# A two-layer token tower with two selective scans: the scan stages' projection in split operands, gates kept in DRAM, and the softplus sum on GpSimd

## The chip, the core and the metric

The kernel runs on one core of a Trainium2 chip. The metric is the device time of one execution in microseconds (us). Three executions of the kernel before gave 3532.77, 3534.84 and 3537.10 us; the median is 3534.84.

## What is computed

The tower takes 2 x 1024 token ids and runs two layers over 2048 tokens of width 1024, all in fp32. The change touches the second layer (and renames some semaphores of the first), whose mixer is this, with the sum around it:

```python
h = h + L1_attn(layernorm(h)); h = h + L1_ffn(layernorm(h))

proj = hidden_states @ W_in.T                      # 1024 -> 4096
u, gate = jnp.split(proj, 2, axis=-1)              # 2048 channels each
u = silu(causal_conv4(u) + conv_b)
dt, Bm, Cm = split(u @ Wx.T, [64, 80])             # each then RMS-normalised
delta = softplus(dt @ Wdt.T + dt_bias)
def step(state, (d_t, B_t, C_t, u_t)):             # 16 states per channel
    dA = exp(d_t[..., None] * A)
    state = dA * state + (d_t * u_t)[..., None] * B_t[:, None, :]
    y_t = einsum('bdn,bn->bd', state, C_t)
y = (ys + u * D_param) * silu(gate)
return y @ W_out.T
```

L1_ffn is a product with a 1024 x 1024 ternary matrix with scales.

## The kernel before

The first layer (`layer0`) ends at about 637 us of the span. The second (`layer1`) treats the tokens as four **units** of 512; units 0 and 1 are the halves of the first sequence, units 2 and 3 those of the second. The 2048 channels are 16 **tiles** of 128. Products are written as `matmul(out, stationary, moving)`. A product of plain fp32 operands shows as two MATMUL records of 512 columns. Where it is written with split operands (a tensor rounded to fp32r and the rest that the rounding left), three products high x high, low x high, high x low stand for one, each one record.

1. **First projection** (unit 0, 666 to 848 us). A loop over the 16 tiles. SyncE loads 512 KB of `W_in` for the u half and 512 KB for the gate half into `ring` (`w_u`, `w_g`, L977 to L981), ScalarE copies each to `wh` (`high_weights`, L1497), VectorE subtracts for `wl` (`low_weights`, L1757), and TensorE makes 2 x 24 split products from them and from `xh`, `xl` (L1206). ScalarE writes SiLU of the gate to `sg`, which holds all 16 tiles in SBUF (L1482).
2. **Scan stages**, one per unit. For each tile j: GpSimd multiplies delta and u (L1171), then makes the four blocks `dBu` of four states each (L1179), two of them in flight, adds pairs of `g` for four of the eight pairs of states (`fold`, L1164), and multiplies the finished y of tile j-1 by its gate (`gated`, L1158). ScalarE makes exp(delta x A) for 16 states in PSUM (L1589) and the softplus of tile j+1 in four steps (`softplus`, L1440): Relu to `delta`, Abs, Exp and Ln, the last of which goes to the PSUM bank DL. VectorE runs 16 scans (L1817), the product with C for each pair of states (L1835), `finish_y` for tile j-1 after the fourth scan (L1739), and `make_delta` after the eighth (L1734): it adds the Ln in PSUM to the Relu part. TensorE sums the products over the states with an identity (L1342).
3. In the scan stages of units 0, 1 and 2, TensorE also projects the **next** unit, tile j-1 during tile j: 16 fp32 products from `ring` and the transposed activations `xT` (`project_step`, L1219), placed by `PROJECT_AT` as 8 ahead of the first y sum and 2 ahead of each of four others, then the convolution as 4 products with diagonal tap matrices (L1206). Tile 15 of the next unit has its 16 products and its convolution after the scan's end. In units 0 to 2 most tiles are inside a hardware loop of two tiles per pass; the first and last ones are unrolled (`tiles`, L953).
4. After the scans of units 0, 1 and 3 come the output product, the sum with the residual, layernorm and the ternary product (split operands, L1369). There the rows of unit K+2 are normalised and transposed as well: the banks are copied to `xT` by ScalarE (`transposed`, L1433), which TensorE awaits before it transposes the ffn's input. Unit 2 (`LATE`) skips this part: its output and ternary products are spread over the scan of unit 3 (`late_step`, L1284), whose weights pass through six half-row buffers (`HALVES`).

SyncE issues all of these transfers in program order, and an issue that waits holds up all behind it. What a tile waits for is counted by semaphores: a wait on `s_y` or `s_yt` is one for GpSimd's gate product or VectorE's `finish_y`.

The line that sums the softplus, and the two that project, are:

```python
tt_(delta[:, par, :], ps[:, DL, :], delta[:, par, :], ALU.add).then_inc(s_delta, 1)          # L1734, VectorE

ins = nc.tensor.matmul(ps[:, bank, :], ring[:, slot, P * k:P * k + P], xT[:, k, :],          # L1219, TensorE
                       start=(k == 0), stop=(k == KT - 1))
```

## Time and profile before

| what | value |
|---|---|
| three runs, median (lowest to highest) | 3534.84 us (3532.77 to 3537.10) |
| the profiled execution, its own time | 3536.26 us |
| its span | 3534.4 us |
| TensorE busy | 3113.0 us (88%) |
| VectorE busy | 2568.9 us (73%) |
| GpSimd busy | 1805.7 us (51%) |
| ScalarE busy | 1567.1 us (44%) |
| DMA | 278.74 MB, 79 GB/s mean |

The span is that of the traced instructions; 1.9 us of the execution lie around it. The shares are means over stages that differ: VectorE works next to nothing but the scan stages at full, TensorE is near full in nearly all.

### The profile page before, as it was taken

The page shows a single profiled execution, that of the slowest core. Times are in us where ns is not written, and L with a number is a line of the kernel's source. Part 1 is how long each engine was busy: PE and PEld are TensorE (multiplying, and loading weights), DVE is VectorE, ACT ScalarE, POOL GpSimd, SP SyncE. Part 2 cuts the span into 40 slices and gives each one's busy share as a digit, 9 for nine tenths or more (in the row PEclk, how much of TensorE's full clock was granted, in tenths as well). Part 3 has the DMA queues.
Part 4 walks back from the last instruction along what each step waited for, and adds up shares of the span by engine and source line. Part 5 has one row for each costly group of instructions (what it writes and reads, how often), then busy time and mean ns, then how long its engine had stood idle before and what let it go on. Part 6 is the DMA issues. An engine that isn't in the chain of part 4 may idle for free.

```text
span 3534.4 us, 30197 instructions
## 1 busy us (share of the span) xinstructions
PE 3113.0 (88%) x8668; PEld 1612.7 (46%) x8668; DVE 2568.9 (73%) x2715; ACT 1567.1 (44%) x2778; POOL 1805.7 (51%) x758
## 2 busy tenths in 40 slices
PE   3699999698799999988999999889999978778787
PEld 1344444486344444763444447634444433333275
DVE  2555553343899996459999964599999499999834
ACT  2232331243566664235666642356666343444321
POOL 6133120000688884008888840088888287877600
PEclk9799999899899999988999999889999989899898
DMA  8323410222011112440111124201111134334251
GB/s 221 64 60 84 83 24 24 89 97 88 16 46 46 46 46 84 153 140 25 46 46 43 42 91 152 84 25 46 46 49 47 65 102 132 101 127 138 75 187 71
DMA packets 112289, 278.74 MB, mean 79 GB/s; under 512 B 12678, under 2 KB 28608, under 8 KB 112064
## 3 DMA queue, kind: packets, MB, share of 16 engines
q1 hardware_dynamic: 102976, 244.00, 20.6%
q0 software_dynamic: 9216, 33.56, 4.9%
q8 instruction: 47, 0.77, 0.1%
q14 instruction: 50, 0.41, 0.0%
HBM read 239.76 MB, written 37.75 MB: 79 GB/s over the span
## 4 chain that ended last, share of the span: by engine, by line
PE 33%; DVE 28%; ACT 9%; issue 8%; POOL 1%; ACTq 1%; DVEq 1%; DMA 0%; POOLq 0%; SPq 0%
DVE l_ps L1817 19%; PE l_ps L1369 11%; PE l_ps L1206 11%; DVE l_g L1835 7%; PE l_ps L1342 4%; PE l_ps L1219 3%; PE l_ps L1296 3%; ACT l_ps L1589 2%; ACT L1490 1%; POOL l_dBu L1179 1%; ACT l_s L1444 1%; ACT l_spl L1446 1%; ACT l_taps L1456 1%; PE l_ps L1200 1%; ACT l_u L1490 1%
## 5 line engine op out<-in xcount | busy, mean ns | idle before, releaser
L1179 POOL TENSOR_TENSOR l_dBu<-l_s,l_rep 128x2048 f32<-128x2048 f32 x256 | 1160.4, 4534 | 58.5 <-DVE l_ps L1817 58.1
L1342 PE MATMUL l_ps<-l_g,l_ident 128*128 128x512 f32 x1536 | 790.0, 640 | 171.7 <-DVE l_g L1835 170.0
L1589 ACT ACTIVATE l_ps<-l_s,l_cols 128x512 f32<-128x512 f32 x1024 | 676.6, 683 | 438.2 <-DVE l_g L1835 405.9
L1219 PE MATMUL l_ps<-l_xT,l_ring 128*128 128x512 f32 x1536 | 701.2, 595 | 3.4 <-ACT l_u L1490 3.4
L1835 DVE TENSOR_TENSOR l_g<-l_ps,l_rep 128x1024 f32<-128x1024 f32 x512 | 625.4, 1221 | 27.8
L1817 DVE TENSOR_TENSOR_SCAN l_ps<-l_ps,l_state,l_dBu 128x512 f32<-128x512 f32 x512 | 630.5, 1275 | 4.9 <-ACT l_ps L1589 4.3
L1817 DVE TENSOR_TENSOR_SCAN l_ps<-l_ps,l_dBu 128x512 f32<-128x512 f32 x512 | 598.4, 1214 | 0.2
L1342 PEld LDWEIGHTS l_ps<-l_g,l_ident 128*128 128x128 f32 x1536 | 300.2, 202 | 607.0 <-issue 387.7
L1219 PEld LDWEIGHTS l_ps<-l_xT,l_ring 128*128 128x128 f32 x1536 | 287.9, 190 | 384.4 <-issue 382.2
L1171 POOL TENSOR_TENSOR l_s<-l_s,l_u 128x512 f32<-128x512 f32 x64 | 81.7, 1276 | 728.1 <-DVE l_rep L1789 728.1
L1164 POOL TENSOR_TENSOR l_g<-l_g 128x512 f32<-128x512 f32 x256 | 325.1, 1270 | 51.6 <-DVE l_g L1835 41.5
L362 PE MATMUL l_ps<-l_w_base,l_xTb 128*128 128x512 f32 x512 | 229.2, 599 | 0.0
L1158 POOL TENSOR_TENSOR l_u<-l_u,l_sg (+1 forms) x64 | 81.4, 1273 | 247.6 <-DVE l_u L1739 247.6
L289 POOL DMA_INDIRECT l_H<-in_tok_W,l_idx x64 | 91.1, 1423 | 222.0 <-DMA l_H<-in_tok_W,l_idx 126.5
L1743 DVE TENSOR_TENSOR l_wl<-l_ring,l_wh 128x1024 fp32r<-128x1024 f32 x56 | 68.5, 1225 | 164.0 <-ACT l_wh L1500 98.0
L1863 DVE TENSOR_TENSOR l_yl<-l_yr,l_yh 128x512 fp32r<-128x512 f32 x48 | 33.2, 692 | 198.9 <-ACT l_wh L1632 198.9
L1206 PE MATMUL l_ps<-l_up,l_taps 128*128 128x512 f32 x384 | 172.7, 592 | 0.0
L1574 ACT ACTIVATE l_state<-l_ps 128x2 f32 (+1 forms) x256 | 43.0, 169 | 286.9 <-DVE l_g L1835 282.1
L362 PEld LDWEIGHTS l_ps<-l_w_base,l_xTb 128*128 128x128 f32 x512 | 97.4, 193 | 119.9 <-issue 119.9
L1369 PE MATMUL l_ps<-l_wh,l_yh 128*128 128x512 f32 x384 | 120.1, 394 | 10.7 <-DVE l_wl L1743 10.7
L1296 PE MATMUL l_ps<-l_ring,l_xT 128*128 128x512 f32 x256 | 120.6, 598 | 2.0 <-issue 1.5
L1369 PE MATMUL l_ps<-l_wl,l_yh 128*128 128x512 f32 x384 | 118.8, 391 | 0.0
(221 smaller groups left out, 3922.6 us busy)
## 6 DMA issues: line engine op xcount, KB each, us to landing
l_ring<-in_w_in SPq DMA_DIRECT2D x128, 512.0 KB, 3.5
l_w_out_rows<-in_w_out SPq DMA_DIRECT2D x48, 512.0 KB, 3.7
...
```

Source lines behind the costliest of these rows:

```text
L289: nc.gpsimd.indirect_dma_start(out=H[:, c % 2, tt, :], out_offset=None, in_=a["tok_W"], in_offset=bass.IndirectOffsetOnAxis(ap=idx[:, c * ...
L362: nc.tensor.matmul(out, xTb[:, k, P * tt:P * tt + P], w_base[:, k, cols_], start=(k == 0), stop=False)
L1164: nc.gpsimd.tensor_tensor(g[:, p % 4, 0, :], g[:, p % 4, 0, :], g[:, p % 4, 1, :], ALU.add)\
L1179: nc.gpsimd.tensor_tensor(dBu[:, q % 2, :, :], du[:, par, :].unsqueeze(1).to_broadcast([P, 4, BANK]), rep[:, 4 * q:4 * q + 4, :], ALU.mult ...
L1206: ins = nc.tensor.matmul(out_, lhsT, rhs, start=(n == 0), stop=(n == len(parts) - 1))
L1219: ins = nc.tensor.matmul(ps[:, bank, :], ring[:, slot, P * k:P * k + P], xT[:, k, :], start=(k == 0), stop=(k == KT - 1))
L1296: nc.tensor.matmul(ps[:, UB + h, :], rows_, halves[q % HALVES], start=(i in (0, DT)), stop=False).then_inc(s_step, 1)
L1342: ins = nc.tensor.matmul(ps[:, YB, :], ident[:], g[:, p % 4, n, :], start=(at_ == 0 and n == 0), stop=(at_ == 7))
L1369: ins = nc.tensor.matmul(ps[:, 2 * t + h, :], l, w[r][:, BANK * h:BANK * h + BANK], start=(first and n == 0), stop=(last and n == 2))
L1589: nc.scalar.activation(ps[:, HB + n % 4, :], delta[:, par, :], ACT.Exp, scale=column(j, A_0 + n))\
L1817: nc.vector.tensor_tensor_scan(ps[:, HB + n % 4, :], ps[:, HB + n % 4, :], dBu[:, (n // 4) % 2, n % 4, :], init, ALU.mult, ALU.add)\
L1835: tt_(g[:, p % 4, :, :], h2, rep[:, NS + 2 * p:NS + 2 * p + 2, :], ALU.mult).then_inc(s_g, 1)
```

## The change

Four things change in the second layer.

- **Split weights in DRAM, split projection.** During the first projection SyncE also stores both parts of each weight tile (`wh`, `wl`) to a DRAM tensor `w_in_split`, 2 x 512 KB per half tile. In the scan stages `w_u` and `w_g` load both parts (1 MB each) into `ws`, and `project_step` makes three split products instead of one fp32 product. The activations of the next unit are kept as `Th` (ScalarE's copy) and `Tl` (VectorE's rest, 8 instructions `low_tiles` ahead of the scan of unit 0 and in the parts between scans of units 0 and 1); TensorE awaits `Tl` where it awaited `xT`. ScalarE may round the next weight tile only when the store of the last has landed.
- **Gates through DRAM.** `sg` is gone. ScalarE writes the gate of a tile to one of two buffers, SyncE stores it (`keep_gate`) and loads it a stage later (`gate_load`) to one of two buffers that GpSimd reads.
- **Softplus sum on GpSimd.** For tiles 1 to 15 ScalarE's Ln stays in SBUF (`spl`) and GpSimd adds it to `delta` after its third block of `dBu`; the first tile of a unit keeps `make_delta`.
- `HALVES` goes from 6 to 8, in `ring`, which is 4 rows now; in the first layer four semaphores become one.

The diff, cut to its core (hunks of `layer0`, declarations and loop bookkeeping left out):

```diff
-DELTA_AT = 3
+DELTA_AFTER = 2
-HALVES = 6
+HALVES = 8
...
-        sg = sb("l1_sg", [P, DT, BANK])
-        xT = sb("l1_xT", [P, KT, BANK])
+        sg_new = sb("l1_sg_new", [P, 2, BANK])
+        sg_old = sb("l1_sg_old", [P, 2, BANK])
+        xT = sb("l1_xT", [P, 2 * KT, BANK])
-        ring = sb("l1_ring", [P, 2, HID])
+        ring = sb("l1_ring", [P, 4, HID])
+        Th = at("Th", 0, [P, KT, BANK], FR, base=xT_at)
+        Tl = at("Tl", 16 * KB, [P, KT, BANK], FR, base=xT_at)
+        ws = at("w_in_parts", 0, [P, 2, 2, HID], FR, base=ring_at)
...
# SyncE
             def w_u(K, i):
-                sp.dma_start(ring[:, 0, :], slice3(a["w_in"], i)).then_inc(s_winu, 16)
+                sp.dma_start(ws[:, 0, :, :].bitcast(FP), parts_of(i)).then_inc(s_winu, 16)
...
+            def keep_parts(i, slot):
+                for part, w in enumerate((wh, wl)):
+                    sp.dma_start(ws_dram[bass.ds(i + DT * slot, 1), :, part, :].rearrange("a p n -> p (a n)"),
+                                 w[:, slot, :].bitcast(FP)).then_inc(s_wst[slot], 16)
+            def keep_gate(K, i, par):
+                sp.wait_ge(s_sg, K * DT + i + 2)
+                sp.dma_start(slice3(sg_dram, K * DT + i), sg_new[:, par, :]).then_inc(s_sgs[par], 16)
+            def gate_load(K, j, par):
+                sp.dma_start(sg_old[:, par, :], slice3(sg_dram, K * DT + j)).then_inc(s_sgl[par], 16)
+            def project_0_transfers(i, par, more):
+                for slot in range(2):
+                    sp.wait_ge(s_wl[slot], i + 1)
+                    if more:
+                        w_raw(i + 1, slot)
+                    keep_parts(i, slot)
+                    if slot == 0 and not (isinstance(i, int) and i == 0):
+                        keep_gate(0, i - 1, 1 - par)
...
                 def tile_transfers(j, par, half, early, last, K=K, more=more):
+                    if more and early >= 2:
+                        keep_gate(K + 1, j - 2, par)
                     if early >= 1:
                         sp.wait_ge(s_y, m)
                         sp.dma_start(slice3(y_dram, m - 1), tile(u, j - 1)).then_inc(s_ys[1 - par], 16)
+                        if not last:
+                            gate_load(K, j + 1, 1 - par)
...
+                if K == LATE:
+                    keep_gate(K + 1, DT - 1, 1)
...
# GpSimd
                 def gated(j, par, half, K=K):
+                    pool.wait_ge(s_sgl[par], (half + (K * (DT // 2) + 1)) * 16)
                     pool.wait_ge(s_yt, K * DT + j + 2)
-                    nc.gpsimd.tensor_tensor(tile(u, j), tile(u, j), tile(sg, j), ALU.mult).then_inc(s_y, 1)
+                    apart(pool, s_apart_pool)
+                    nc.gpsimd.tensor_tensor(tile(u, j), tile(u, j), sg_old[:, par, :], ALU.mult).then_inc(s_y, 1)
...
+                        if q == DELTA_AFTER and last is not True:
+                            pool.wait_ge(s_spl, m + 2)
+                            nc.gpsimd.tensor_tensor(delta[:, 1 - par, :], spl[:], delta[:, 1 - par, :], ALU.add)\
+                                .then_inc(s_delta, 1)
...
# TensorE
-                ins = nc.tensor.matmul(ps[:, bank, :], ring[:, slot, P * k:P * k + P], xT[:, k, :],
-                                       start=(k == 0), stop=(k == KT - 1))
+                for n, (part, x) in enumerate(((0, Th), (0, Tl), (1, Th))):
+                    ins = nc.tensor.matmul(ps[:, bank, :], ws[:, slot, part, P * k:P * k + P], x[:, k, :],
+                                           start=(k == 0 and n == 0), stop=(k == KT - 1 and n == 2))
...
             pe.wait_ge(s_xT, 16)
+            pe.wait_ge(s_Tl, 8)
...
                     pe.wait_ge(s_xT, 2 * x0 + 8)
+                    pe.wait_ge(s_Tl, 8 * (K + 2))
...
# ScalarE
-                    nc.scalar.activation(ps[:, DL, :], spl[:], ACT.Ln, bias=1.0).then_inc(s_spl, 1)
+                    nc.scalar.activation(ps[:, DL, :] if isinstance(j, int) and j == 0 else spl[:], spl[:], ACT.Ln, bias=1.0).then_inc(s_spl, 1)
...
             def high_weights(i, slot):
                 act.wait_ge((s_winu, s_wing)[slot], 16 * i + 16)
+                if not (isinstance(i, int) and i == 0):
+                    act.wait_ge(s_wst[slot], 32 * i)
...
# VectorE
             project_norm(1, 4)
+            low_tiles(8, range(4), Tl, Th, s_Tl)
             normalise_dt_b_c(0)
...
-                        if p == DELTA_AT and not last:
-                            make_delta(K, j + 1, 1 - par)
...
                 for t in range(4):
+                    if t == 2 and K + 2 < UNITS:
+                        low_tiles(x0 - 8, range(4), Tl, Th, s_Tl)
```

The instructions of GpSimd for tile 1 of unit 0 (unrolled; `l_s` is `delta` and `du`, which share a buffer), before:

```order
L1171 TENSOR_TENSOR l_s<-l_s,l_u 128x512
L1164 TENSOR_TENSOR l_g<-l_g 128x512
L1179 TENSOR_TENSOR l_dBu<-l_s,l_rep 128x2048
L1164 TENSOR_TENSOR l_g<-l_g 128x512
L1179 TENSOR_TENSOR l_dBu<-l_s,l_rep 128x2048
L1158 TENSOR_TENSOR l_u<-l_u,l_sg 128x512
L1164 TENSOR_TENSOR l_g<-l_g 128x512
L1179 TENSOR_TENSOR l_dBu<-l_s,l_rep 128x2048
L1164 TENSOR_TENSOR l_g<-l_g 128x512
L1179 TENSOR_TENSOR l_dBu<-l_s,l_rep 128x2048
```

and with the change, where the third line from the end is the added sum:

```order
L1228 TENSOR_TENSOR l_s<-l_s,l_u 128x512
L1221 TENSOR_TENSOR l_g<-l_g 128x512
L1236 TENSOR_TENSOR l_dBu<-l_s,l_rep 128x2048
L1221 TENSOR_TENSOR l_g<-l_g 128x512
L1236 TENSOR_TENSOR l_dBu<-l_s,l_rep 128x2048
L1215 TENSOR_TENSOR l_u<-l_u,l_sg_old 128x512
L1221 TENSOR_TENSOR l_g<-l_g 128x512
L1236 TENSOR_TENSOR l_dBu<-l_s,l_rep 128x2048
L1242 TENSOR_TENSOR l_s<-l_spl,l_s 128x512
L1221 TENSOR_TENSOR l_g<-l_g 128x512
L1236 TENSOR_TENSOR l_dBu<-l_s,l_rep 128x2048
```

One more instruction of the fold's shape stands between the third `dBu` and the fold that follows it, so the fourth `dBu` and all of the next tile come behind it.

The DMA issues of SyncE from the end of unit 2's scan, before:

```order
L1076 DMA gated_y<-l_u 128x512
L1081 DMA l_w_x<-in_w_x 128x1792
L1083 DMA l_w_dt<-in_w_dt 64x128
L1033 DMA l_xT<-gated_y 128x16x128
L1040 DMA l_xT<-residual 128x1024
L1026 DMA l_ring<-in_w_out 128x512 x4
L1026 DMA l_late_half_3122<-in_w_out 128x512
```

and with the change:

```order
L1126 DMA gated_y<-l_u 128x512
L1005 DMA gates<-l_sg_new 128x512 x2
L1135 DMA l_w_x<-in_w_x 128x1792
L1137 DMA l_w_dt<-in_w_dt 64x128
L1081 DMA l_xT<-gated_y 128x16x128
L1088 DMA l_xT<-residual 128x1024
L1074 DMA l_ring<-in_w_out 128x512 x8
```

The load of `w_x` stood right behind the last y store; now the stores of two gates stand ahead of it, the second of them that of tile 15 of the next unit.

VectorE between unit 0's output product and its ternary product, before:

```order
L1887 TENSOR_SCALAR l_ring<-l_H,l_mv,l_rstd 128x1024 x2
L1743 TENSOR_TENSOR l_xl<-l_ps,l_xh 128x4x128 x2
L1887 TENSOR_SCALAR l_ring<-l_H,l_mv,l_rstd 128x1024
L1743 TENSOR_TENSOR l_xl<-l_ps,l_xh 128x4x128 x2
L1887 TENSOR_SCALAR l_ring<-l_H,l_mv,l_rstd 128x1024
L1743 TENSOR_TENSOR l_xl<-l_ps,l_xh 128x4x128 x4
```

and with the change:

```order
L1959 TENSOR_SCALAR l_ring<-l_H,l_mv,l_rstd 128x1024 x2
L1814 TENSOR_TENSOR l_Tl<-l_ps,l_Th 128x4x128 x8
L1814 TENSOR_TENSOR l_xl<-l_ps,l_xh 128x4x128 x2
L1959 TENSOR_SCALAR l_ring<-l_H,l_mv,l_rstd 128x1024
L1814 TENSOR_TENSOR l_xl<-l_ps,l_xh 128x4x128 x2
L1959 TENSOR_SCALAR l_ring<-l_H,l_mv,l_rstd 128x1024
L1814 TENSOR_TENSOR l_xl<-l_ps,l_xh 128x4x128 x4
```

The eight instructions that make `Tl` stand ahead of the first split of the ffn's input.

## Rows read from the trace of the kernel before

**Rows 1.** Busy time by stretch: engines' busy us (x instructions), clock, DMA share, GB/s
```profile
core 0: us, PE busy (x) PEld busy (x) DVE busy (x) ACT busy (x) POOL busy (x), PEclk, DMA share, GB/s
700.00:800.00 100.00, 100.00 (x443) 82.84 (x442) 41.64 (x45) 41.22 (x67) 0.00 (x0) 1.00 0.30 98
1100.00:1200.00 100.00, 99.62 (x228) 42.27 (x227) 99.27 (x90) 64.45 (x126) 88.96 (x35) 1.00 0.13 42
3000.00:3200.00 200.00, 156.85 (x320) 63.32 (x318) 189.74 (x168) 84.50 (x134) 156.47 (x63) 0.89 0.34 108
```

**Rows 2.** Timeline of VectorE, one looped tile of unit 0: start us, duration us, line
```profile
1119.86 0.72 DVE L1739 SCALAR_TENSOR_TENSOR l_u<-l_u,l_cols,l_ps 128x512 f32 x1
...
1125.17 2.34 DVE L1817 TENSOR_TENSOR_SCAN l_ps<-l_ps,l_dBu 128x512 f32<-128x512 f32 x2
1127.42 0.67 DVE L1734 TENSOR_TENSOR l_s<-l_ps,l_s 128x512 f32<-128x512 f32 x1
...
1129.13 2.34 DVE L1817 TENSOR_TENSOR_SCAN l_ps<-l_ps,l_dBu 128x512 f32<-128x512 f32 x2
...
1132.65 2.34 DVE L1817 TENSOR_TENSOR_SCAN l_ps<-l_ps,l_dBu 128x512 f32<-128x512 f32 x2
...
1143.18 2.34 DVE L1817 TENSOR_TENSOR_SCAN l_ps<-l_ps,l_dBu 128x512 f32<-128x512 f32 x2
...
1148.94 0.72 DVE L1739 SCALAR_TENSOR_TENSOR l_u<-l_u,l_cols,l_ps 128x512 f32 x1
```

**Rows 3.** Timeline of TensorE at the end of unit 0's scan
```profile
1380.64 13.97 PE L1219 MATMUL l_ps<-l_xT,l_ring 128*128 128x512 f32 x32 [0.89 <-ACT l_u L1490]
```

**Rows 4.** Timeline of GpSimd over the tile of rows 2
```profile
1120.75 1.28 POOL L1158 TENSOR_TENSOR l_u<-l_u,l_sg  x1 [3.21 <-DVE l_u L1739]
...
1136.10 4.53 POOL L1179 TENSOR_TENSOR l_dBu<-l_s,l_rep 128x2048 f32<-128x2048 f32 x1
```

**Rows 5.** Timeline of SyncE's DMA issues, two passes of the first projection
```profile
704.45 0.33 SPq L978 DMA_DIRECT2D l_ring<-in_w_in  x1
...
715.32 0.33 SPq L978 DMA_DIRECT2D l_ring<-in_w_in  x1
```

**Rows 6.** Busy time of two short stretches, columns as in rows 1
```profile
1470.00:1480.00 10.00, 10.00 (x46) 8.29 (x45) 3.65 (x4) 2.04 (x3) 0.00 (x0) 1.00 0.98 345
1680.00:1690.00 10.00, 8.87 (x21) 3.71 (x20) 9.69 (x9) 3.31 (x6) 8.86 (x4) 1.00 0.15 52
```

**Rows 7.** Timeline of VectorE in the last unit's scan
```profile
3103.68 2.46 DVE L1817 TENSOR_TENSOR_SCAN l_ps<-l_ps,l_state,l_dBu 128x512 f32<-128x512 f32 x2
...
3107.77 2.46 DVE L1817 TENSOR_TENSOR_SCAN l_ps<-l_ps,l_state,l_dBu 128x512 f32<-128x512 f32 x2
...
3111.47 2.46 DVE L1817 TENSOR_TENSOR_SCAN l_ps<-l_ps,l_state,l_dBu 128x512 f32<-128x512 f32 x2
```

**Rows 8.** Timeline of ScalarE after unit 2's scan: start us, us
```profile
2786.53 0.60 ACT L1482 ACTIVATE l_sg<-l_ps 128x512 f32<-128x512 f32 x1 [6.18 <-PE l_ps L1219]
2789.96 0.69 ACT L1490 ACTIVATE l_u<-l_ps,l_cols 128x512 f32<-128x512 f32 x1 [2.84 <-PE l_ps L1206]
```

**Rows 9.** DMA issues in 2770:2800 (issues, KB each, median us to landing)
```profile
l_w_x<-in_w_x SPq DMA_DIRECT2D x1, 896.0 KB, 5.0
```

**Rows 10.** VectorE's groups in 660:675: the split of the first unit's activations
```profile
L1743 DVE TENSOR_TENSOR l_xl<-l_ps,l_xh 128x512 fp32r<-128x512 f32 x8 | 4.9, 678 | 0.0
```

**Rows 11.** Timeline of the engines ahead of unit 0's scan
```profile
862.17 0.81 DVE L1703 TENSOR_SCALAR l_s<-l_s,l_mv,l_rstd 128x1024 f32<-128x1024 f32 x1 [0.60 <-ACT l_rstd L1431]
...
865.05 0.60 ACT L1436 ACTIVATE l_xT<-l_ps 128x512 f32<-128x512 f32 x1 [0.26 <-PE l_ps L1200]
```

**Rows 12.** Timeline of VectorE between unit 0's output product and ternary product
```profile
1511.16 1.53 DVE L1887 TENSOR_SCALAR l_ring<-l_H,l_mv,l_rstd 128x1024 f32<-128x1024 f32 x2
```

**Rows 13.** The same stretch of TensorE
```profile
1514.35 3.60 PE L1200 MATMUL l_ps<-l_ident,l_ring 128*128 128x128 f32 x16 [1.03 <-ACT l_xT L1436]
```

**Rows 14.** Timeline of ScalarE, the rounding of a weight tile in the first projection
```profile
712.84 1.06 ACT L1500 ACTIVATE l_wh<-l_ring 128x1024 fp32r<-128x1024 f32 x1
```

144 lines of the change are left out of this document (84 added, 60 removed).

## The prediction

> **What bounds the kernel now.** I read the busy time by stretch first. The span's total (TensorE 88%, VectorE 73%) mixes stages; the stretches separate them [rows 1]. In the first projection TensorE is busy 100 us in 100 and VectorE 42: TensorE sets the time. In a scan of units 0 to 2 both look full, VectorE 99.27% and TensorE 99.62%, so the next view has to say which sets the pace. In unit 3, which projects nothing, VectorE is busy 95% and TensorE 78%, at a granted clock of 0.89.
>
> The timeline of VectorE then gives one tile: `finish_y` starts at 1119.86 and again at 1148.94, a period of 29.08 us [rows 2], and VectorE's own instructions fill it. TensorE's share of that tile is about 29.0 us by the stretch. A tile has 66 records (32 project, 24 sum y, 8 convolve, 2 make dt), and 32 of them in a row take 13.97 us [rows 3], so 0.436 each or 28.8 us together. So a gain on VectorE alone would soon meet TensorE, and a gain on TensorE alone would meet VectorE at once. The change takes from both. The third engine, GpSimd, is busy 89% [rows 1]; it waits 3.2 us for `finish_y` ahead of each gate product [rows 4]. That is the room for what it is given.
>
> **The change, part by part.** The sum is made against the profiled execution's own 3536.3 us, 1.4 above the median of the runs.
>
> *Softplus sum off VectorE, units 0 to 2.* The pair of scans with `make_delta` behind it starts at 1125.17 and the next pair at 1129.13: 3.96 us. The next interval without it is 3.52 [rows 2]. So it costs 0.44 us of VectorE's stream and not its own 0.67, as its start and end overlap its neighbours. It leaves 15 tiles in each of three units: 45 x 0.44 = **-19.8 us**, if nothing else takes the pace.
>
> TensorE has to follow to 28.64 us a tile. A pass of the first projection is 48 split products, and its first issues are 10.87 us apart (704.45 to 715.32) [rows 5]: 0.226 each. Sixteen fp32 products take 13.97, the 48 split products that replace them 10.87, so TensorE's tile shrinks by 3.1 us to about 25.7, 90% of the new period. A stretch in which it was busy 88.7% had clock 1.00 [rows 6].
>
> GpSimd has to follow too. From `finish_y` to the gate product are 0.89 us, from there to the end of the next tile's first `dBu` 19.88 (1120.75 to 1136.10 + 4.53) [rows 4], and from the scan that uses that block to the next `finish_y` 5.76 (1143.18 to 1148.94) [rows 2]. That loop is 26.5 us now. The added sum has the gate product's shape, 1.28 us; with 0.15 for its waits, my estimate from the spaces between its instructions, the loop is 28.0 against a tile of 28.64. It fits with 0.7 us. The two 1 MB loads, the gate's store and its load make 2.6 MB a tile where 1.3 went at 42 GB/s and a DMA share of 0.13 [rows 1]: some 0.27, hidden.
>
> *Unit 3.* There the pair with the sum takes 4.09 us (3103.68 to 3107.77), the next 3.70 [rows 7]: 0.39 x 15 = 5.9. VectorE idles 5% of that stretch for others, so not all of it arrives. I take **-5**, between 0 and -9 (the upper end if the two more half-row buffers also take away waits).
>
> *Tails of the scans.* Tile 15 of the next unit is projected behind the scan, on the path: 13.97 us after unit 0 [rows 3], 10.87 with split operands. Units 0 and 1: 2 x 3.1 = **-6.2**.
>
> *Tail of unit 2.* The same 3.1 us are saved, but the load of `w_x` now stands behind the store of the last gate. Before, that gate was written by 2787.13 and the last u by 2790.65, where the `W_x` product could start [rows 8]. Three us earlier the gate is ready at 2784.0. The load takes 5.0 us from issue [rows 9], the gate's 0.26 MB ahead of it some 0.8 at the highest rate shown, 345 GB/s [rows 6], and 0.4 for the issues: 2790.2. Gain **-0.5**, between -3.1 (the load lands in time) and +1.
>
> *Split of the activations.* Eight VectorE instructions make a `Tl`, 4.9 us for eight of this shape [rows 10]. Ahead of unit 0's scan VectorE is free from 862.98 and its last input is there at 865.65 [rows 11]: six pieces, then two, end at 867.9. The `W_x` product, which needed only ScalarE's copy, waits for that: **+2.3**. Between unit 0's output and ternary products VectorE is free from 1512.69 [rows 12] and the eight end at 1517.6; TensorE started its next transposes at 1514.35 [rows 13]: +3.3, and the same after unit 1: **+6.6**. Bounds: 0 if TensorE's wait is made up for in the layernorm's own chain, +14 if all three times 4.9 lie on the path.
>
> *First projection.* A pass loads 1.05 MB in 10.87 us. Now it also stores 2.10 MB of parts and 0.26 MB of gates: 3.41 MB, or 313 GB/s. At 98 GB/s the DMA share was 0.30 [rows 1], 327 GB/s if scaled to full; the highest stretch moved 345 [rows 6]. So a pass wants 9.9 to 10.4 us of the DMA engines, 91 to 96% of what it has. ScalarE rounds into a slot 8.39 us after SyncE issued that slot's transfers (704.45 to 712.84) [rows 5, 14]; a slot's load and stores are 1.57 MB, 4.6 to 4.8 us, and the short transfer's landing time comes on top. Both fit, barely. I take **+1**; bounds 0 and +24 (1.5 us in each of 16 passes).
>
> Costed at nothing: the gate's detour in a scan stage (its load is issued a whole tile ahead of its use, 29 us), the first layer's semaphores.
>
> Sum: -19.8 - 5 - 6.2 - 0.5 + 2.3 + 6.6 + 1 = -21.6; 3536.3 - 21.6 = 3514.7, or 3513.3 as a median.
>
> A rule against the change: the Trainium skill's page "TensorE: Matmul & The Clock Gate", section "HAM oscillation — how this bites in real kernels", says that a TensorE that pauses between bursts is throttled again and starts the next burst at half clock. By it the scans of units 0 to 2 would lose what they gain, which is the third rival's 3533; by the row at 88.7% and clock 1.00 they don't.
>
> **The rivals.**
>
> *GpSimd becomes the bound (0.12).* If the added sum with its semaphores costs over 0.7 us more than taken, GpSimd's loop sets the tile. For it: three engines then lie within 10% of the period, and its `dBu` is in turn held by the scans. Against: the 3.2 us wait that it has. The tile stays near 29.1, the scans give nothing: 3513 + 20 = 3533, no change.
>
> *The DMA engines set the first projection (0.13), slower.* The place is the wait of ScalarE for the stores of the parts. It decides from 10.87 us on. What it must eat is 21.6 us, 1.35 a pass; for slower than before by more than the band below, a pass of over 12.7 us, which is 3.41 MB at under 269 GB/s. Nothing here shows a stretch of stores at that weight; a mixed one in a scan did 323 (42 over 0.13) [rows 1], but such a ratio of small numbers is rough. At 250 GB/s a pass takes 13.6: 16 x 2.8 = 44, about 3557.
>
> *TensorE's clock (0.05), slower.* With 10% gaps it may be granted less, as in unit 3 at 78% busy and 0.89 [rows 1]. 25.7 us of work at 0.89 fill 28.9: the scans' gain is gone, 3533. At 0.86 the tile is 30.0, 45 x 0.9 above today: 3574. For it, unit 3; against, the 88.7% row.
>
> *It gives less than said (0.1).* The tails and `Tl` cancel, and the scans follow halfway, since a y sum that waits for VectorE's last product is not helped by TensorE's room: about 3525.
>
> **How the numbers follow.** The forecast has 0.60, with its own range 3504 to 3524. The range over all reaches from 3502 to 3541, where the GpSimd case and a mild DMA case lie inside. A change of 0.2% (7 us) is about what a measurement of this kernel can tell from none. Faster by more, below 3528: the forecast, the lesser gain and a little of the others, 0.71. Within: GpSimd, mild DMA, 0.15. Slower: 0.14.
>
> **What would show it.** `finish_y` in unit 0's loop every 28.6 us, VectorE still at 99% and TensorE near 90% with clock 1.00; GpSimd waits about 1.5 us ahead of the gate product instead of 3.2. SyncE's first issue of a pass every 10.87 us, DMA share above 0.9 there. The tail of tile 15 in 10.9 us. The `W_x` product 2.3 us later after its last copy, the transposes 3.3 later. It is wrong if a tile stays at 29.1, if ScalarE in the first projection waits for a store, or if the clock in the scans of units 0 to 2 is below 0.95.

## The result

The changed kernel took 3517.72 us (median of 6 runs, 3514.09 to 3519.78), the kernel before 3533.81 (6 runs). The ratio is 0.9949, 95% interval 0.9937 to 0.9960: 16.1 us less, inside the range of the prediction and 4.4 us above its forecast.

The page of the changed kernel, its span, the engines and the memory traffic:

```profile
span 3517.9 us, 32142 instructions
...
PE 2999.9 (85%) x9436; PEld 1753.0 (50%) x9436; DVE 2559.5 (73%) x2679; ACT 1567.6 (45%) x2778; POOL 1883.3 (54%) x818
...
HBM read 306.87 MB, written 88.08 MB: 112 GB/s over the span
```

TensorE is busy 113 us less than before, VectorE 9 us less, GpSimd 78 us more. DMA moved 396.26 MB instead of 278.74.

Busy time by stretch, columns as in [rows 1]:

```profile
core 0: us, PE busy (x) PEld busy (x) DVE busy (x) ACT busy (x) POOL busy (x), PEclk, DMA share, GB/s
720.00:800.00 80.00, 80.00 (x354) 66.27 (x353) 33.61 (x36) 31.51 (x50) 0.00 (x0) 1.00 0.90 317
1100.00:1200.00 100.00, 91.68 (x285) 52.29 (x284) 99.13 (x88) 66.36 (x130) 94.49 (x40) 1.00 0.27 95
3000.00:3200.00 200.00, 153.26 (x315) 62.63 (x314) 190.10 (x164) 83.50 (x132) 165.74 (x70) 0.89 0.36 114
```

In the first projection the DMA share went from 0.30 to 0.90 and TensorE is still busy without a gap. In unit 0's scan VectorE is as full as before, TensorE fell from 99.6 to 91.7 us in 100 at clock 1.00, GpSimd rose from 89.0 to 94.5. Unit 3 looks as it did, DVE 190 of 200, clock 0.89.

The timeline of VectorE for one looped tile of unit 0, to be held against [rows 2]:

```profile
1121.53 0.72 DVE L1810 SCALAR_TENSOR_TENSOR l_u<-l_u,l_cols,l_ps 128x512 f32 x1
...
1126.84 2.34 DVE L1889 TENSOR_TENSOR_SCAN l_ps<-l_ps,l_dBu 128x512 f32<-128x512 f32 x2
...
1130.35 2.33 DVE L1889 TENSOR_TENSOR_SCAN l_ps<-l_ps,l_dBu 128x512 f32<-128x512 f32 x2
...
1133.86 2.34 DVE L1889 TENSOR_TENSOR_SCAN l_ps<-l_ps,l_dBu 128x512 f32<-128x512 f32 x2
...
1150.15 0.72 DVE L1810 SCALAR_TENSOR_TENSOR l_u<-l_u,l_cols,l_ps 128x512 f32 x1
```

The period is 28.62 us (1121.53 to 1150.15), 0.46 less than 29.08, and two pairs of scans are 3.51 apart everywhere, as the 3.96 of the sum is gone. GpSimd over the same tile, against [rows 4]:

```profile
1122.43 1.29 POOL L1215 TENSOR_TENSOR l_u<-l_u,l_sg_old 128x512 f32 x1 [1.56 <-issue]
...
1129.48 1.27 POOL L1242 TENSOR_TENSOR l_s<-l_spl,l_s 128x512 f32<-128x512 f32 x1
...
1151.14 1.30 POOL L1215 TENSOR_TENSOR l_u<-l_u,l_sg_old 128x512 f32 x1 [1.69 <-issue]
```

It now waits 1.6 us ahead of the gate product, where it waited 3.2; the row names no releaser, but the product starts 0.18 us behind the end of `finish_y` (1122.25). The sum itself takes 1.27. The tail of tile 15 on TensorE, against [rows 3], first and last of its rows:

```profile
1378.48 0.47 PE L1281 MATMUL l_ps<-l_Th,l_w_in_parts 128*128 128x512 f32 x1 [0.89 <-ACT l_u L1554]
...
1389.46 2.74 PE L1267 MATMUL l_ps<-l_up,l_taps 128*128 128x512 f32 x6
```

48 split products in 10.98 us (1378.48 to 1389.46) stand where the 32 records took 13.97.

Adding up the stages tells where the 16 us went. Each number is the distance between two starts in the timelines: ScalarE's first and last rounding of a weight tile in the first projection, and VectorE's first and last `finish_y` of each unit. "Sum alone" and "combined" are experiments below, each from its own profiled execution.

| stage | before | changed | difference | forecast | sum alone | combined |
|---|---|---|---|---|---|---|
| to the first rounding | 663.08 | 664.59 | +1.51 | 0 | 663.72 | 662.66 |
| first projection | 174.08 | 174.00 | -0.08 | +1 | 175.50 | 174.19 |
| to unit 0's first | 107.13 | 109.85 | +2.72 | +2.3 | 108.01 | 107.21 |
| scan of unit 0 | 435.50 | 429.20 | -6.30 | -6.6 | 429.68 | 430.28 |
| to unit 1 | 254.00 | 254.01 | +0.01 | +0.2 | 253.58 | 252.37 |
| scan of unit 1 | 449.85 | 443.67 | -6.18 | -6.6 | 444.28 | 443.63 |
| to unit 2 | 252.57 | 252.19 | -0.38 | +0.2 | 251.51 | 251.32 |
| scan of unit 2 | 435.46 | 429.14 | -6.32 | -6.6 | 429.67 | 429.15 |
| to unit 3 | 99.04 | 98.94 | -0.10 | -0.5 | 98.16 | 95.76 |
| scan of unit 3 | 485.88 | 484.65 | -1.23 | -5 | 484.75 | 481.82 |
| to the end | 177.81 | 177.71 | -0.10 | 0 | 178.44 | 177.81 |
| span | 3534.4 | 3517.9 | -16.5 | -21.6 | 3517.3 | 3506.2 |

The sum alone had its first projection at 175.50 here and at 174.11 in its second profiled execution. The first stage is all of layer 0. It lay between 658.25 and 664.59 us in the profiled executions of the kernels below, without order by kernel, so its +1.5 is no effect of the change, and stages are compared from the first rounding on: 2871.3 us before, 2853.3 changed, 18.0 less. Unit 3's term missed, and in the tail of unit 2 a right total hides a step that the forecast lacked.

**Ahead of unit 0's scan.** The `W_x` product waits for the splits of `Tl`, as forecast. TensorE before and changed:

```profile
865.70 15.71 PE L1206 MATMUL l_ps<-l_u,l_w_x 128*112 128x512 f32 x32 [0.69 <-ACT l_xT L1436]
```

```profile
869.31 16.38 PE L1267 MATMUL l_ps<-l_u,l_w_x 128*112 128x512 f32 x32 [2.86 <-issue]
```

The wait grew by 2.17 us (2.3 forecast). The product itself took 0.67 more, at a mean granted clock of 0.85 instead of 0.89; in the profiled executions of all kernels it lies between 15.5 and 16.6 us, so that part is not the change's own.

**Unit 3.** Its tiles come in cycles of four. Before they took 31.18, 33.08, 31.72 and 33.91 us, now 30.80, 33.51, 31.82 and 33.52. Two gave the 0.39 us of the sum, one grew by 0.1. The one of 33.08 grew by 0.43: it holds the layernorm step of the late work, a VectorE tensor_scalar of 128x1024 from SBUF to SBUF (L1807, now L1879). GpSimd and VectorE there before:

```profile
3049.86 4.52 POOL L1179 TENSOR_TENSOR l_dBu<-l_s,l_rep 128x2048 f32<-128x2048 f32 x1 [0.95 <-DVE l_ps L1817]
```

```profile
3053.39 1.54 DVE L1807 TENSOR_SCALAR l_xT<-l_xT,l_mv,l_rstd 128x1024 f32<-128x1024 f32 x1
```

and changed:

```profile
3033.86 4.51 POOL L1236 TENSOR_TENSOR l_dBu<-l_s,l_rep 128x2048 f32<-128x2048 f32 x1
```

```profile
3036.48 2.44 DVE L1879 TENSOR_SCALAR l_xT<-l_xT,l_mv,l_rstd 128x1024 f32<-128x1024 f32 x1
```

The instruction took 1.54 us and now 2.44. Its end lies 0.55 us behind the end of the `dBu` block on GpSimd in both: 3049.86 + 4.52 = 3054.38 and 3054.93; 3033.86 + 4.51 = 3038.37 and 3038.92. The same shape takes 0.81 where GpSimd is idle [rows 11]. So it seems to stand until GpSimd's instruction ends, and the added sum has shifted GpSimd so that it ends later; experiments 1, 5 and 8 test this.

**Tail of unit 2.** TensorE's row of the `W_x` product, and the busy time of two stretches of it:

```profile
2774.97 15.68 PE L1267 MATMUL l_ps<-l_u,l_w_x 128*112 128x512 f32 x32 [2.89 <-DMA l_w_x<-in_w_x]
```

```profile
2775.00:2779.70 4.70, 4.70 (x7) 1.82 (x8) 0.00 (x0) 0.00 (x0) 0.00 (x0) 0.64 1.10 345
2779.80:2790.00 10.20, 10.20 (x25) 4.21 (x24) 0.00 (x0) 0.00 (x0) 0.00 (x0) 1.00 0.60 221
```

It waited 2.89 us for `w_x`, as the forecast had it. Then TensorE ran its first 4.7 us at a granted clock of 0.64 (a mean of its two levels, 1.2 and 2.4 GHz), and the product took 15.68 us where 32 such records took 13.96 before.

### The profile page after: what moved, and what is told of

Same layout as the page of the kernel before. It is cut to its first block, busy times and chain, and to the rows that moved or that the text cites. A ratio compares the mean times of both kernels' runs of the same rounds, so it can differ in the third digit from the quotient of the medians.

```text
span 3517.9 us, 32142 instructions
## 1 busy us (share of the span) xinstructions
PE 2999.9 (85%) x9436; PEld 1753.0 (50%) x9436; DVE 2559.5 (73%) x2679; ACT 1567.6 (45%) x2778; POOL 1883.3 (54%) x818
## 2 busy tenths in 40 slices
DMA packets 139943, 396.26 MB, mean 113 GB/s; under 512 B 15750, under 2 KB 31680, under 8 KB 127424
## 4 chain that ended last, share of the span: by engine, by line
PE 35%; DVE 26%; issue 9%; ACT 8%; POOL 2%; DMA 1%; ACTq 0%; DVEq 0%; POOLq 0%; SPq 0%
DVE l_ps L1889 18%; PE l_ps L1267 12%; PE l_ps L1432 11%; DVE l_g L1905 6%; PE l_ps L1405 6%; PE l_ps L1359 3%; PE l_ps L1281 2%; ACT l_ps L1660 1%; POOL l_dBu L1236 1%; ACT L1554 1%; ACT l_s L1508 1%; ACT l_taps L1520 1%; ACT l_spl L1510 1%; PE l_ps L1261 1%; ACT l_u L1554 1%
## 5 line engine op out<-in xcount | busy, mean ns | idle before, releaser
L1905 DVE TENSOR_TENSOR l_g<-l_ps,l_rep 128x1024 f32<-128x1024 f32 x512 | 626.3, 1223 | 32.3 <-DVE l_ps L1889 0.9
L1281 PE MATMUL l_ps<-l_Th,l_w_in_parts 128*128 128x512 f32 x1536 | 593.5, 443 | 4.3 <-ACT l_u L1554 4.3
L1281 PEld LDWEIGHTS l_ps<-l_Th,l_w_in_parts 128*128 128x128 f32 x1536 | 289.3, 188 | 140.6 <-issue 71.2
L1281 PE MATMUL l_ps<-l_Tl,l_w_in_parts 128*128 128x512 f32 x768 | 301.0, 392 | 0.0
L1215 POOL TENSOR_TENSOR l_u<-l_u,l_sg_old 128x512 f32 (+1 forms) x64 | 82.5, 1289 | 196.3 <-issue 136.9
L1359 PE MATMUL l_ps<-l_ring,l_xT 128*128 128x512 f32 x384 | 179.4, 602 | 3.0 <-issue 1.5
L1281 PEld LDWEIGHTS l_ps<-l_Tl,l_w_in_parts 128*128 128x128 f32 x768 | 145.1, 189 | 66.2 <-issue 43.6
```

The costliest lines, as they stand in the source:

```text
L1281: ins = nc.tensor.matmul(ps[:, bank, :], ws[:, slot, part, P * k:P * k + P], x[:, k, :], start=(k == 0 and n == 0), stop=(k == KT - 1 and ...
L1359: nc.tensor.matmul(ps[:, UB + h, :], rows_, halves[q % HALVES], start=(i in (0, DT)), stop=False).then_inc(s_step, 1)
L1905: tt_(g[:, p % 4, :, :], h2, rep[:, NS + 2 * p:NS + 2 * p + 2, :], ALU.mult).then_inc(s_g, 1)
```

## The experiments

**1. The sum back on VectorE**, in the changed kernel.

```diff
-                            nc.gpsimd.tensor_tensor(delta[:, 1 - par, :], spl[:], delta[:, 1 - par, :], ALU.add)\
-                                .then_inc(s_delta, 1)
...
-                    nc.scalar.activation(ps[:, DL, :] if isinstance(j, int) and j == 0 else spl[:], spl[:], ACT.Ln, bias=1.0).then_inc(s_spl, 1)
+                    nc.scalar.activation(ps[:, DL, :], spl[:], ACT.Ln, bias=1.0).then_inc(s_spl, 1)
...
+                        if p == 3 and not last:
+                            make_delta(K, j + 1, 1 - par)
```

> The changed kernel with the softplus sum back on VectorE (Ln to PSUM, the sum behind the eighth scan); split projection and gates through DRAM stay. Theory (VectorE sets the pace of the scans): looped tiles of units 0 and 2 return from 28.63 to 29.08 us, TensorE drops to about 89% busy, scans of units 0 to 2 get 19 to 20 us longer, GpSimd waits about 3.2 us ahead of the gate product; time about 3537, ratio to the kernel before 0.999 to 1.001. In unit 3 the tile with the layernorm step, which grew from 33.08 to 33.51, should fall to about 33.1, if its growth was the tensor_scalar of VectorE held until GpSimd's dBu product ended (1.53 to 2.44 us), since GpSimd is then earlier by 1.3 us. Rival (the split projection bought the shorter tile): tiles stay at 28.6 and the time at 3518.

Measured: 3538.10 us, ratio 1.0005 (0.9995 to 1.0015). The looped tiles of units 0 and 2 are back at 29.08, those of unit 1 at 30.02; the three scans 436.5, 449.0 and 435.2 us. The layernorm tile of unit 3 is back at 33.09, with GpSimd and VectorE as follows:

```profile
3045.59 4.52 POOL L1236 TENSOR_TENSOR l_dBu<-l_s,l_rep 128x2048 f32<-128x2048 f32 x1 [0.89 <-DVE l_ps L1885]
```

```profile
3049.12 1.54 DVE L1875 TENSOR_SCALAR l_xT<-l_xT,l_mv,l_rstd 128x1024 f32<-128x1024 f32 x1
```

The end is again 0.55 us behind GpSimd's (3050.11 and 3050.66), the instruction 1.54. So the whole gain of the change hangs on the sum, and its shift of GpSimd made the layernorm step slower. One thing stays: the last tile of units 0 and 2, where `finish_y` waits for TensorE, takes 26.51 us as in the changed kernel and not 26.85, which is the projection's doing.

**2. The sum alone on GpSimd**, in the kernel before.

```diff
+                        if q == 2 and last is not True:
+                            pool.wait_ge(s_spl, m + 2)
+                            nc.gpsimd.tensor_tensor(delta[:, 1 - par, :], spl[:], delta[:, 1 - par, :], ALU.add)\
+                                .then_inc(s_delta, 1)
...
-                    nc.scalar.activation(ps[:, DL, :], spl[:], ACT.Ln, bias=1.0).then_inc(s_spl, 1)
+                    nc.scalar.activation(ps[:, DL, :] if isinstance(j, int) and j == 0 else spl[:], spl[:], ACT.Ln, bias=1.0).then_inc(s_spl, 1)
...
-                        if p == DELTA_AT and not last:
-                            make_delta(K, j + 1, 1 - par)
```

> The kernel before with the softplus sum alone moved to GpSimd, projection in fp32 and gates in SBUF as before. Theory (TensorE is next with 66 records of 0.436 us, 28.8 us a tile): looped tiles of unit 0 between 28.7 and 28.9 us with TensorE 99 to 100% busy, time 3520 to 3526, ratio 0.996 to 0.998. Rival A (TensorE's records can be packed to 0.4275 us, 28.2 us a tile, so it doesn't bind): tiles 28.63 as in the changed kernel, time 3518 to 3520, and the split projection is worth only the tails, which its Tl splits eat. Rival B (a full TensorE delays y sums): tiles stay at 29.08, time 3533.

Measured: 3511.31 us, ratio 0.9930 (0.9914 to 0.9947). The busy time of a stretch in unit 0 and the two `finish_y` in it:

```profile
1100.00:1200.00 100.00, 100.00 (x231) 43.16 (x230) 99.14 (x88) 64.99 (x128) 93.90 (x40) 1.00 0.14 46
```

```profile
1120.32 0.72 DVE L1743 SCALAR_TENSOR_TENSOR l_u<-l_u,l_cols,l_ps 128x512 f32 x1
...
1148.94 0.72 DVE L1743 SCALAR_TENSOR_TENSOR l_u<-l_u,l_cols,l_ps 128x512 f32 x1
```

TensorE is busy 100 us in 100 and VectorE's period is 28.62 all the same (one tile near the end of the loop takes 28.81). TensorE keeps up with 32 fp32 records, and its busy share does not tell how much room is left: it was 99.6% with tiles of 29.08 as well. Rival A was right that TensorE doesn't bind; its 0.4275 us a record isn't shown. The last tile of units 0 and 2 takes 26.84 us here, as in the kernel before.

**3. Both once more, side by side**, since the first timings (0.9949 and 0.9930) had overlapping intervals.

> The changed kernel once more, beside the kernel with the sum alone. From the first rounding of a weight tile in the first projection to the end of the span it took 2853.3 us and the one with the sum alone 2853.6, while layer 0, which both share, varied by 6 us between runs. Theory (the sum on GpSimd is all of the gain; split projection and gates through DRAM give 0): both have the same ratio within their intervals, about 0.994. Rival (the sum alone is faster, as the first timing had it, 0.993 against 0.9949): they differ by 0.002.

> As above: ratio 0.994, equal to the changed kernel's within the intervals; the rival expects 0.9925 to 0.993.

Measured: changed 0.9946 (0.9933 to 0.9958), sum alone 0.9942 (0.9929 to 0.9955). From the first rounding to the end: changed 2853.3 and 2853.7, sum alone 2853.6 and 2850.6. The two cannot be told apart by their times; split projection, gates through DRAM and the two more half-row buffers together give nothing that shows, and at most cost 3 us. What each of the three does alone wasn't measured.

**4. No Tl.** The second of the three split products takes `Th` in place of `Tl`. The number of products stays; the kernel leaves out the low part of the next unit's activations and counts high x high twice, so its result is not the right one.

```diff
-                for n, (part, x) in enumerate(((0, Th), (0, Tl), (1, Th))):
+                for n, (part, x) in enumerate(((0, Th), (0, Th), (1, Th))):
...
-            pe.wait_ge(s_Tl, 8)
...
-                    pe.wait_ge(s_Tl, 8 * (K + 2))
...
-            low_tiles(8, range(4), Tl, Th, s_Tl)
...
-                    if t == 2 and K + 2 < UNITS:
-                        low_tiles(x0 - 8, range(4), Tl, Th, s_Tl)
```

> The changed kernel without the instructions that make Tl and without the waits for it; the projection's second product takes Th in place of Tl, so the low part of the activations is left out. Theory (the Tl splits lie on the path at three places): the W_x product of unit 0 starts 2.2 to 3 us earlier after the last copy, the transposes between output and ternary product 3.3 earlier in units 0 and 1; time 8 to 10 us less than the changed kernel, about 3509, ratio 0.992 to 0.993. Rival (the layernorm chain behind makes up for it): less than 4 us.

Measured: 3508.72 us, ratio 0.9919 (0.9903 to 0.9936); 2843.6 from the first rounding, 9.7 less than changed. The stages: 106.97 to unit 0's first `finish_y` (-2.9), 250.62 and 248.85 between scans (-3.4, -3.3). That is all the splits of `Tl` and no more, but for the `W_x` product ahead of unit 0's scan, which took 0.4 us less by its clock. The place between the two products in the changed kernel, VectorE and then TensorE, against [rows 12, 13]:

```profile
1506.21 1.53 DVE L1959 TENSOR_SCALAR l_ring<-l_H,l_mv,l_rstd 128x1024 f32<-128x1024 f32 x2
1507.65 4.87 DVE L1814 TENSOR_TENSOR l_Tl<-l_ps,l_Th 128x512 fp32r<-128x512 f32 x8
```

```profile
1512.62 3.53 PE L1261 MATMUL l_ps<-l_ident,l_ring 128*128 128x128 f32 x16 [4.25 <-issue]
```

The eight splits start when VectorE is through with the second row block and end at 1512.52; TensorE's transposes start at 1512.62.

**5. A second instruction on GpSimd**, of the sum's shape.

```diff
-                            nc.gpsimd.tensor_tensor(delta[:, 1 - par, :], spl[:], delta[:, 1 - par, :], ALU.add)\
-                                .then_inc(s_delta, 1)
+                            nc.gpsimd.tensor_tensor(delta[:, 1 - par, :], spl[:], delta[:, 1 - par, :], ALU.add)
+                            nc.gpsimd.tensor_tensor(spl[:], spl[:], spl[:], ALU.add).then_inc(s_delta, 1)
```

The signal that `delta` is ready comes after the second instruction now.

> The changed kernel with a second GpSimd instruction of 128x512 behind the sum (it doubles spl, which nobody reads after). Theory of the prediction (GpSimd's loop of gate product, dBu blocks and scans is 28.0 us long): 1.28 us more make it 29.2 to 29.3, looped tiles of unit 0 29.2, scans of units 0 to 2 longer by 25 to 30 us, time about 3545. Rival (its wait of 1.6 us ahead of the gate product is free room): tiles stay at 28.63, time 3518.

Measured: 3524.49 us, ratio 0.9969 (0.9958 to 0.9980). GpSimd, then VectorE's `finish_y` and a scan between:

```profile
1118.58 1.29 POOL L1215 TENSOR_TENSOR l_u<-l_u,l_sg_old 128x512 f32 x1 [0.97 <-issue]
...
1125.62 1.27 POOL L1242 TENSOR_TENSOR l_s<-l_spl,l_s 128x512 f32<-128x512 f32 x1
1126.85 1.04 POOL L1243 TENSOR_TENSOR l_spl<-l_spl 128x512 f32<-128x512 f32 x1
...
1147.66 1.30 POOL L1215 TENSOR_TENSOR l_u<-l_u,l_sg_old 128x512 f32 x1 [1.05 <-issue]
```

```profile
1146.67 0.72 DVE L1810 SCALAR_TENSOR_TENSOR l_u<-l_u,l_cols,l_ps 128x512 f32 x1
...
1162.77 2.35 DVE L1889 TENSOR_TENSOR_SCAN l_ps<-l_ps,l_dBu 128x512 f32<-128x512 f32 x2 [0.20 <-POOL l_dBu L1236]
...
1175.70 0.72 DVE L1810 SCALAR_TENSOR_TENSOR l_u<-l_u,l_cols,l_ps 128x512 f32 x1
```

The looped tiles of units 0 and 2 take 29.02 us, 0.39 more, for an instruction that took 1.04 and pushed what is behind it by 1.00 (1126.85 to 1127.85). So 0.6 us of room were left, close to the 0.7 of the prediction. GpSimd's loop is 29.0 us now and it sets the tile: a scan waits 0.11 to 0.22 us for `dBu`, a wait that the changed kernel's looped tiles don't have. GpSimd itself still waits 1.0 us in each for `finish_y`: an engine in a loop with another is full before it is busy all the time. The total was expected too high (3545), since the tiles of unit 1 stay at 29.57: they have 0.9 us more room. Unit 3 grew by 3.1 us, and its layernorm step to 3.43, again 0.55 behind the end of GpSimd's block (3041.92):

```profile
3037.41 4.51 POOL L1236 TENSOR_TENSOR l_dBu<-l_s,l_rep 128x2048 f32<-128x2048 f32 x1
```

```profile
3039.04 3.43 DVE L1879 TENSOR_SCALAR l_xT<-l_xT,l_mv,l_rstd 128x1024 f32<-128x1024 f32 x1
```

**6. More stores in the first projection**, one and two more of 512 KB a slot, awaited by ScalarE.

```diff
+                for part, w in enumerate((wh, wl)[:1]):
+                    sp.dma_start(ws_dram[bass.ds(i + DT * slot + 2 * DT, 1), :, part, :].rearrange("a p n -> p (a n)"),
+                                 w[:, slot, :].bitcast(FP)).then_inc(s_wst[slot], 16)
...
-                    act.wait_ge(s_wst[slot], 32 * i)
+                    act.wait_ge(s_wst[slot], 48 * i)
...
```

With two more stores both parts are stored again and the count is 64.

> The changed kernel with one more 512 KB store per slot in the first projection (the high part once more, to DRAM that nobody reads), which ScalarE awaits as well. 4.46 MB a pass with both slots. Theory (the change filled the DMA engines to about 0.9 and no further; they give 345 to 352 GB/s): a pass takes 12.7 to 12.9 us instead of 10.87, the first projection 28 to 31 us longer. Rival (the transfers are far from a limit at 314 GB/s, share 0.89): pass stays at 10.87.

> The same with two more stores per slot, 5.5 MB a pass. Theory: 15.6 to 16 us a pass, each further 1.05 MB costs 3.0 us. Rival (something else than the rate, such as the landing time of a store, sets the pass): another slope.

One run each: 3530.36 and 3552.02 us. Stretches of the first projection with one more store, what ScalarE waited for in it, and with two more:

```profile
720.00:800.00 80.00, 79.40 (x341) 62.74 (x340) 33.01 (x37) 32.38 (x49) 0.00 (x0) 1.00 1.02 392
```

```profile
ACT l_wh L1569 <- DMA w_in_split<-l_wh: 60.0, 28, 3.2
```

```profile
720.00:800.00 80.00, 68.28 (x287) 52.63 (x286) 27.12 (x31) 27.71 (x42) 0.00 (x0) 1.00 1.02 411
```

Passes took 11.4 and 13.4 us (ScalarE's roundings, 704.86 to 756.12 for four and a half passes, 702.79 to 756.51 for four), at 392 and 411 GB/s. The whole first projection took 184.38 and 212.11 us, 10.4 and 38.1 more than changed, or 0.7 and 2.5 a pass. The expectation of 12.7 to 12.9 and 15.6 to 16 was wrong: it took 345 to 352 GB/s for the limit, and it is at least 411. The place is the expected one: ScalarE waits for stores, which it never does in the changed kernel. Most of its 60 us with one more store are no cost, as it used to wait for TensorE there, and TensorE is still busy 79.40 us in 80. From one more store to two a pass grows by 2.0 us for 1.05 MB, which at 411 GB/s would be 2.6, so with one more store the transfers bind only part of the time. The changed kernel uses 317 of these 411 GB/s; one more MB a pass already costs it 0.5 to 0.7 us.

**7. The last gate's store behind w_x.**

```diff
-                if K == LATE:
-                    keep_gate(K + 1, DT - 1, 1)
...
                     sp.dma_start(w_dt[:], a["w_dt"][0, :, :]).then_inc(s_wdt, 16)
+                    keep_gate(K + 1, DT - 1, 1)
```

> The changed kernel with the store of unit 3's last gate moved behind the loads of w_x and w_dt after unit 2's scan. Theory (the W_x product waited 2.89 us for w_x behind that store, and TensorE then ran a part of it at half clock, 15.68 us instead of 13.96): the wait for the load is gone, the product takes about 14.0 us, and the stretch from unit 2's last finish_y to unit 3's first falls from 98.9 to between 94.5 and 96.5 us. Rival (the chain behind waits for something else, as the stretch was 99.0 before the change as well): it stays at 98 to 99.

One run: 3507.30 us. The `W_x` product:

```profile
2766.72 13.96 PE L1266 MATMUL l_ps<-l_u,l_w_x 128*112 128x512 f32 x32 [0.87 <-ACT l_u L1553]
```

It waits for ScalarE as in the kernel before, takes 13.96 us, and the stretch to unit 3 is 95.29 us, 3.65 less than changed. Unit 3's scan took 482.21, 2.4 less, which was not expected; its tiles fell into another order of waits. From the first rounding on it is 2846.8, 6.6 less.

**8. The layernorm step from PSUM.** `Htb` is ScalarE's copy of `sums`, which stay in PSUM until the transposes.

```diff
-                        ts_(Xtb, Htb, mv[:, 0, 0:1], rstd[:, 0:1], ALU.subtract, ALU.mult).then_inc(s_ltx, 1)
+                        ts_(Xtb, sums, mv[:, 0, 0:1], rstd[:, 0:1], ALU.subtract, ALU.mult).then_inc(s_ltx, 1)
```

> The changed kernel with one operand of unit 3's layernorm step changed: the tensor_scalar reads the sums in PSUM, of which Htb is the copy, instead of Htb in SBUF. Theory (VectorE's fp32 tensor_scalar from SBUF to SBUF stands still until the GpSimd instruction that is running ends: its end lies 0.55 us after the end of dBu in both kernels, 1.53 and 2.44 us long): the instruction takes 1.0 to 1.3 us whatever GpSimd does, the tile with it falls from 33.5 to 32.2 to 32.5, unit 3 gets 4 to 5 us shorter, if the late work does not hold the next finish_y. Rival (the DMA or a slow SBUF read stretches it, or the tile is held by TensorE): the duration stays above 2 us, or the tile stays at 33.5.

Measured: 3515.69 us, ratio 0.9946 (0.9930 to 0.9963). GpSimd and VectorE:

```profile
3029.91 4.52 POOL L1236 TENSOR_TENSOR l_dBu<-l_s,l_rep 128x2048 f32<-128x2048 f32 x1
```

```profile
3032.53 1.32 DVE L1879 TENSOR_SCALAR l_xT<-l_ps,l_mv,l_rstd 128x1024 f32<-128x1024 f32 x1
```

The instruction takes 1.32 us in all four places and ends at 3033.85, 0.6 us ahead of the end of the block beside it (3034.43). So it was GpSimd that held it, and only the form that reads SBUF. The price is that this form takes 1.32 us where the other takes 0.81 beside an idle GpSimd [rows 11]. The Trainium skill says why on the page "SBUF — State Buffer", section "Who interferes with whom": a `tensor_scalar` of VectorE between SBUF operands can take the ports that it shares with GpSimd, and the one that issues first has them for its whole instruction. The trace agrees: in all 11 profiled executions with the SBUF form, 44 instructions, the end lies 0.55 us behind that of GpSimd's block, which had started first. Experiment 8 shows that the hold goes with the SBUF source; that it is the ports isn't shown by a run. Unit 3 shrank by 2.8 us and not 4 to 5: its layernorm tiles took 32.3, 32.5, 33.1 and 32.6, but two of the tiles behind them 32.8 and 33.3 instead of 31.8.

**9. Sum and PSUM edit on the kernel before.**

> The kernel before with two edits alone: the softplus sum on GpSimd and the layernorm step of unit 3 reading the sums in PSUM. Theory: unit 3 2 to 4 us shorter than with the sum alone, 2850 to 2851 us from the first rounding to the end, ratio about 0.993. Rival (the PSUM edit only pays with eight half-row buffers): no difference from the sum alone.

Measured: 3514.11 us, ratio 0.9930 (0.9914 to 0.9946), where the sum alone had 0.9942 in the same rounds. From the first rounding on it is 2850.6 us, the expected number, but by luck: the sum alone had 2850.6 as well. Unit 3's scan is 484.75 us, the same as with the sum alone: the layernorm tiles are 0.5 to 1 us shorter and two of the tiles behind them 1.4 and 1.5 longer, where TensorE holds `finish_y`. The rival's outcome came in; whether by the number of half-row buffers, as it says, wasn't tried.

**10. Three repairs together** in the changed kernel: experiments 7 and 8, and the splits placed earlier.

```diff
-            project_norm(1, 4)
-            low_tiles(8, range(4), Tl, Th, s_Tl)
+            project_norm(1, 4, range(2))
+            low_tiles(8, (0,), Tl, Th, s_Tl)
+            project_norm(1, 4, (2,))
+            low_tiles(8, (1,), Tl, Th, s_Tl)
+            project_norm(1, 4, (3,))
+            low_tiles(8, (2, 3), Tl, Th, s_Tl)
...
-                    pe.wait_ge(s_Tl, 8 * (K + 2))
...
                 for t in range(4):
+                    if K + 2 < UNITS:
+                        pe.wait_ge(s_Tl, 8 * (K + 1) + 2 * t + 2)
                     transposes(t, ring, x0 + t + 1)
```

> The changed kernel with three repairs: the last gate's store behind w_x; the layernorm step of unit 3 from PSUM; the Tl splits earlier (tiles 0 and 1 between the layernorms ahead of unit 0's scan, and TensorE's transposes between output and ternary product waiting for the split of their own two banks only). Theory: 6.6 and 2.8 us as measured alone, 1 to 1.5 us at unit 0 and 1.5 to 2 each in units 0 and 1 from the splits, 13 to 15 in all: about 2839 us from the first rounding to the end, ratio 0.990 to 0.991. Rival (the repairs overlap in unit 3, where TensorE's late work holds finish_y, and the splits are made up for by the layernorm chain): 8 to 10 us, ratio 0.992.

Measured: 3502.16 us, ratio 0.9901 (0.9885 to 0.9917), against 0.9946 for the changed kernel in the same rounds. TensorE's transposes of the ffn's input:

```profile
1506.10 3.67 PE L1260 MATMUL l_ps<-l_ident,l_ring 128*128 128x128 f32 x16 [1.02 <-ACT l_Th L1500]
1511.28 3.54 PE L1260 MATMUL l_ps<-l_ident,l_ring 128*128 128x128 f32 x16 [1.51 <-DVE l_ring L1963]
```

They start 1.0 us behind ScalarE's copy again, as in [rows 13], but the next group then waits for VectorE: of the 3.3 us, 1.6 and 0.9 came back (252.37 and 251.32 between scans). From the first rounding on it is 2843.5, 9.8 less than changed: between expectation and rival. Ahead of unit 0's scan 2.6 us came back, of which its first tile took 1.1 again. By the stages the ratio would be 0.992 (27.8 us less than before in 3535); the measured one is lower, and its runs lie 17 us apart (3492.78 to 3509.40), so its last digits mean little. No other kernel tried has a lower ratio, but by the stages it is level with experiment 4 (2843.6 us), whose result isn't the right one.

## Why the prediction was right, and where not

- *VectorE sets the pace of the scans, and the sum costs it 0.44 us a tile.* Right: -19.8 forecast, -18.8 measured, tiles of 28.63, and back at 29.08 in experiment 1. The sum's own share is 17.8: only 14 periods of a unit have a sum in them, not 15, and 1.0 us (26.85 to 26.51 in unit 0) comes from the last tile of each unit, where `finish_y` waits for TensorE. That part stays in experiment 1 and is missing in experiment 2.
- *A gain on VectorE alone would soon meet TensorE.* Wrong. TensorE's tile was put at 28.8 us from records of 0.436 in a tail; in a full tile 66 records fit 28.63, so 0.434 each at most. That is a small error, but it hid that the split projection was not needed for the faster tile (experiments 2 and 3).
- *GpSimd fits with 0.7 us.* Right: its wait fell from 3.2 to 1.6 us as said, and the room was 0.6.
- *TensorE's clock holds at 90% busy.* Right for what the tiles need. In the three scans TensorE was busy 92, 90 and 92% at a mean granted clock of 1.00, 0.99 and 1.00. In unit 1's scan it fell to half twice (at 1679.7 and 2058.6 us), and in experiment 1 more often (mean 0.97), but the tiles were no longer for it (29.57 and 30.02 us in its loop, as without). The rule of the Trainium skill (page "TensorE: Matmul & The Clock Gate", section "HAM oscillation — how this bites in real kernels") is that a wait for data between bursts brings half clock for the next one. The pauses in the scans of units 0 and 2, at most 1.56 us, did not bring it; the tail of unit 2 had it after one wait of 2.89 us for a load.
- *Unit 3: -5.* This step failed, though -1.2 lies within its bounds. The sum (0.39 x 15 in the forecast) did leave VectorE's stream in 14 of the 15 periods, 5.5 us. By the tiles, 2.8 of it was lost again in the four layernorm tiles, by the held tensor_scalar; 1.0 in two of the tiles behind them, where a scan now waits 0.47 us for ScalarE's exponentials as others did before; and 0.4 in the first tile. That leaves 1.3; 1.2 was measured. The prediction had looked for waits on TensorE, and for VectorE and GpSimd only as partners that hand over data, not as two engines that can hold one another.
- *Tails and splits cancel.* Right: 48 products in 10.98 us, and the three splits cost 9.7 us (2.9, 3.4, 3.3, some 0.4 of it by the clock) against 8.9 forecast. Two tails give 6, and the third's 3 went into the wait for `w_x` and the clock behind it. The split projection does not earn its own preparation.
- *Tail of unit 2: -0.5*, between -3.1 and +1. Measured -0.1, which is luck: the wait for `w_x` was right; the slow clock behind it (1.7 us) was missed, and part of it was made up for on the way to unit 3. Without both the stage gives 3.65 us more.
- *The rivals.* GpSimd does not set the tile, but 0.6 us more on it does (experiment 5). The stores do not hold the first projection, though one more MB a pass does (experiment 6). The clock cost the scans nothing. Of the lesser gain one half came true, as tails and `Tl` cancel, and the other did not: the scans followed in full.
- *First projection: +1.* Measured -0.1. The capacity of the DMA engines was put at 345 GB/s, the highest rate of a stretch in the trace; it is at least 411. The stretch of 345 (1470 to 1480 us) had a share of 0.98 [rows 6], so the engines were nearly full there too, but 459 of its 1130 packets were under 2 KB, against 1054 of 9471 in the stretch of 411. A nearly full share came with two different rates, so the rate of one mix of transfers is no ceiling for another; whether the small packets are the reason wasn't tested.
